# Feed-forward of a gated cross-attention block: the second sum's product goes in front of the third's, and the change from attention to feed-forward is laid out anew on ScalarE, VectorE and GpSimd

### What is the reference?

```python
x = x + jnp.tanh(g_xattn[0]) * attention(_layernorm(x), ctx_4096, ...)
x = x + jnp.tanh(g_ffn[0]) * ffn(_layernorm(x), weight, bias, lora_A, lora_B, starts)

def ffn(x, weight, bias, lora_A, lora_B, lora_start_indices):
    y = jnp.einsum('bsd,od->bso', x, weight) + bias            # 1024 x 1024
    seg = jnp.searchsorted(lora_start_indices, jnp.arange(B), side='right') - 1
    adapter_idx = jnp.clip(seg - 1, 0, lora_A.shape[0] - 1)
    A, Bw = lora_A[adapter_idx], lora_B[adapter_idx]           # rank 16
    lo = jnp.einsum('bsr,bor->bso', jnp.einsum('bsd,brd->bsr', x, A), Bw)
    return y + jnp.where((seg > 0)[:, None, None], lo, 0)
```

### What was edited?

In the feed-forward the order of the products becomes A11, S1, A12, S4, S2, S3, A22. Two PSUM banks stay with their products; the SBUF homes of the activation operands S1 and S3 are exchanged. The eight additions of product copies to the residual rows are put in another order: those that need the second sum come in front of those that need the third. Around the change of stages the work of ScalarE, VectorE and GpSimd is put in other slots: the normalization of pair 0, the splits of the weight operands, the copies of the transposed rows, and the split of the low-rank weight. TensorE transposes the second half of pair 0 in slot 6 instead of slot 7. In all pairs VectorE makes the low parts of S2 and S4 ahead of the last two outputs, and that of S3 behind the split of the low-rank intermediate; GpSimd makes the sum S4 ahead of the last two additions. The program's work is otherwise the same.

```diff
--- before.py
+++ after.py
@@ -43,15 +43,15 @@
 
 
 
-A11, S1, A12, S4, S3, S2, A22 = PRODUCTS = range(7)
-PRODUCT_BANK = (0, 1, 0, 1, 2, 3, 2)
+A11, S1, A12, S4, S2, S3, A22 = PRODUCTS = range(7)
+PRODUCT_BANK = (0, 1, 0, 1, 3, 2, 2)
 SECOND = (A12, S4, A22)
 BLOCK_BANK = (0, 1, 2, 4)
 
 SUMS = (S1, S2, S4, S3)
 ON_TURN = (A11, A12, A22)
 
-ADDITIONS = ((0, 0, None), (1, 1, None), (3, 1, None), (2, 2, None), (3, 2, 2), (1, 3, 1), (2, 3, 3), (3, 3, 4))
+ADDITIONS = ((0, 0, None), (1, 1, None), (3, 1, None), (1, 3, 1), (2, 3, None), (3, 3, 2), (2, 2, 4), (3, 2, 5))
 PRODUCT_MM = KC // 2 * TERMS
 
 Q_STACK_TERMS = (0, 0, 1)
@@ -139,14 +139,14 @@
         self.q_stack = [home(f"q_stack{i}", [P, 4, KC, P], F32R, (156 + 16 * i) * KB) for i in range(2)]
 
         self.w_op, self.w_full = [], []
-        for o, at in zip(PRODUCTS, (92, 156, 108, 172, 124, 140, 60)):
+        for o, at in zip(PRODUCTS, (92, 156, 108, 172, 140, 124, 60)):
             self.w_op.append([home(f"w_op{o}_{t}", [P, KC // 2, HALF], F32R, (at + 8 * i) * KB)
                               for i, t in enumerate(("hi", "lo"))])
             self.w_full.append(home(f"w_full{o}", [P, KC // 2, HALF], F32, (at + 8) * KB))
         self.w_block = {block: home(f"w_block{block[0]}{block[1]}", [P, KC // 2, HALF], F32, at * KB)
                         for block, at in (((0, 1), 156), ((0, 0), 164), ((1, 1), 172), ((1, 0), 180))}
         self.a_op, self.a_full = [], []
-        for o, at in zip(PRODUCTS, (0, 76, 4, 84, 196, 80, 192)):
+        for o, at in zip(PRODUCTS, (0, 196, 4, 84, 80, 76, 192)):
             self.a_op.append([home(f"a_op{o}_{t}", [P, KC // 2, P], F32R, (at + 2 * i) * KB)
                               for i, t in enumerate(("hi", "lo"))])
             self.a_full.append(home(f"a_full{o}", [P, KC // 2, P], F32, (at + 2) * KB))
@@ -332,7 +332,7 @@
 
 
 
-WF_ORDER = (A11, S1, A12, S4, S3, S2, A22)
+WF_ORDER = tuple(PRODUCTS)
 WF_SUMS = (S3, S1, S2, A22)
 WF_BLOCK = {A11: (0, 0), A12: (1, 0), S4: (1, 1)}
 SUM_HOME = {S3: (1, 1), S1: (0, 1), S2: (0, 0), A22: (1, 0)}
@@ -585,8 +585,8 @@
             load_wf(S4)
         if a.at(BATCHES):
             sp.wait_ge(g.o_done, BATCHES * 2 - 1)
+            load_wf(S2)
             load_wf(S3)
-            load_wf(S2)
             sp.wait_ge(g.o_done, BATCHES * 2)
             load_wf(A22)
             store_x1(a + (-1))
@@ -746,8 +746,8 @@
             if s == 2:
                 sum_values(a + (-1), 1)
             turn_probs(*unit_of(a, s - 2))
-            if a.at(BATCHES) and s in (5, 7):
-                turn_x2(Step(0), (s - 5) // 2)
+            if a.at(BATCHES) and s in (5, 6):
+                turn_x2(Step(0), s - 5)
             fill(a, s, 1)
 
     def turn_x2(i, b):
@@ -835,8 +835,8 @@
         product(i, S4)
         lora_up(i, 1)
         turn_x2(i + 1, 0)
+        product(i, S2)
         product(i, S3)
-        product(i, S2)
         turn_x2(i + 1, 1)
         product(i, A22)
         lora_up(i, 2)
@@ -967,11 +967,14 @@
             if a.at(BATCHES):
                 if s in (1, 2):
                     split_wf(A11, s - 1)
-                if s in (3, 4, 5):
+                if s in (3, 4, 7):
                     for h in range(2):
-                        split_wf((S1, A12, S4)[s - 3], h)
-                if s >= 6:
-                    turned_x2(Step(0), s - 6)
+                        split_wf({3: S1, 4: A12, 7: S4}[s], h)
+                if s in (5, 6):
+                    turned_x2(Step(0), s - 5)
+                if s == 6:
+                    act.wait_ge(g.lb_loaded, 3 * DMA)
+                    nc.scalar.activation(m.lb_hi[:, :], m.lb_raw[:, :], ACT.Copy).then_inc(g.lb_hi, 1)
 
     def turned_x2(i, b):
 
@@ -1018,23 +1021,19 @@
     def feed_forward(i):
         if i.at(0):
             turned_high(i, A22)
-            act.wait_ge(g.lb_loaded, 3 * DMA)
-            nc.scalar.activation(m.lb_hi[:, :], m.lb_raw[:, :], ACT.Copy).then_inc(g.lb_hi, 1)
             for o in SUMS:
                 sum_high(i, o)
         copy_part(i, A11)
         if i.at(0):
             for h in range(2):
-                split_wf(S3, h)
+                split_wf(S2, h)
         copy_part(i, S1)
         if i.at(0):
-            for h in range(2):
-                split_wf(S2, h)
+            for o in (S3, A22):
+                for h in range(2):
+                    split_wf(o, h)
         turned_x2(i + 1, 0)
         copy_part(i, S3)
-        if i.at(0):
-            for h in range(2):
-                split_wf(A22, h)
         turned_x2(i + 1, 1)
         turned_high(i + 1, A22)
         for o in SUMS:
@@ -1286,19 +1285,21 @@
                 if s == 1:
                     split_wo(6)
             if a.at(BATCHES):
-                if s in (1, 4):
-                    row_stats2(Step(0), s // 4)
-                    before_norm(Step(0), s // 4)
-                    norm(Step(0), s // 4)
-                if s in (2, 3):
-                    split_wf(A11, s - 2)
-                if s == 4:
+                if s in (1, 2):
+                    row_stats2(Step(0), s - 1)
+                    before_norm(Step(0), s - 1)
+                    norm(Step(0), s - 1)
+                if s in (3, 4):
+                    split_wf(A11, s - 3)
+                if s == 5:
+                    a_low(Step(0), A11)
+                    a_low(Step(0), A12)
+                if s == 6:
                     split_wf(S1, 0)
-                if s == 5:
                     split_wf(A12, 0)
                 if s == 7:
-                    a_low(Step(0), A11)
-                    a_low(Step(0), A12)
+                    dve.wait_ge(g.lb_hi, 1)
+                    nc.vector.tensor_tensor(m.lb_lo[:, :], m.lb_raw[:, :], m.lb_hi[:, :], ALU.subtract).then_inc(g.lb_lo, 1)
                     attended(Step(BATCHES - 1), 1)
 
     def row_stats2(i, b):
@@ -1360,7 +1361,7 @@
         b, h = divmod(q, 2)
         cols = slice(h * HALF, (h + 1) * HALF)
         need(dve, g.f_done, i.n * 4 + q + 1)
-        need(dve, g.added, i.n * 8 + (q + 5 if q else 1))
+        need(dve, g.added, i.n * 8 + (1, 4, 7, 8)[q])
         if i.at(0) and h == 0:
             dve.wait_ge(g.x1_stored[b], BATCHES // 2 * DMA)
         need(dve, g.out_stored[b], i.n * DMA)
@@ -1389,36 +1390,36 @@
     def feed_forward(i):
         if i.at(0):
             a_low(i, A22)
-            for o in (S1, S2, S4):
-                sum_low(i, o)
+            sum_low(i, S1)
             split_wf(S4, 0)
-            dve.wait_ge(g.lb_hi, 1)
-            nc.vector.tensor_tensor(m.lb_lo[:, :], m.lb_raw[:, :], m.lb_hi[:, :], ALU.subtract).then_inc(g.lb_lo, 1)
-        sum_low(i, S3)
+            sum_low(i, S2)
+            sum_low(i, S4)
         row_stats2(i + 1, 0)
         before_norm(i + 1, 0)
         split_u(i, 0)
         split_u(i, 1)
+        if i.at(0):
+            split_wf(S2, 0)
+        sum_low(i, S3)
         norm(i + 1, 0)
         if i.at(0):
             split_wf(S3, 0)
-            split_wf(S2, 0)
         row_stats2(i + 1, 1)
         before_norm(i + 1, 1)
         outputs(i, 0)
         norm(i + 1, 1)
+        if i.at(0):
+            split_wf(A22, 0)
         a_low(i + 1, A11)
         a_low(i + 1, A12)
-        if i.at(0):
-            split_wf(A22, 0)
         second_sum(i)
         outputs(i, 1)
         a_low(i + 1, A22)
         sum_low(i + 1, S1)
+        sum_low(i + 1, S2)
+        sum_low(i + 1, S4)
         outputs(i, 2)
         outputs(i, 3)
-        sum_low(i + 1, S2)
-        sum_low(i + 1, S4)
 
     need(dve, g.c_hi, 1)
     nc.vector.tensor_tensor(m.cT[1][:, :, 0, :], m.cT_raw[:, :, 0, :], m.cT[0][:, :, 0, :],
@@ -1528,10 +1529,10 @@
                 pool.wait_ge(g.projected, ALL_GROUPS)
                 nc.gpsimd.memset(m.lb_raw[:, :], 0.0).then_inc(g.lb_zeroed, 1)
             if a.at(BATCHES):
-                if s in (3, 5):
-                    split_wf((S1, A12)[s // 2 - 1])
-                if s in (1, 4):
-                    inverse_std2(Step(0), s // 4)
+                if s in (3, 4):
+                    split_wf((S1, A12)[s - 3])
+                if s in (1, 2):
+                    inverse_std2(Step(0), s - 1)
                 if s == 6:
                     split_wf(S4)
 
@@ -1551,6 +1552,8 @@
         in0, in1 = {S1: (a21, a22), S3: (a11, a21), S2: (s1, a11), S4: (a12, s2)}[o]
         need(pool, g.x2_full, i.n * 4 + 4)
         need(pool, g.product, i.n * 7 - 7 + o + 1)
+        if i.at(0) and o == S2:
+            pool.wait_ge(g.o_done, BATCHES * 2)
         if o in (S2, S4):
             need(pool, g.s_full, i.n * 4 + SUMS.index(S1 if o == S2 else S2) + 1)
         nc.gpsimd.tensor_tensor(m.a_full[o][:, :, :], in0, in1, ALU.add if o == S1 else ALU.subtract).then_inc(g.s_full, 1)
@@ -1573,24 +1576,24 @@
         if i.at(0):
             for o in SUMS:
                 operand_sum(i, o)
-        for n in range(3):
-            add_part(i, n)
+        add_part(i, 0)
+        if i.at(0):
+            split_wf(S2)
```

(11 more changed lines are left out.)

### What did one profiled run look like?

The page is one execution under the profiler, slowest core; times in us unless marked ns, Lnnn a source line. Parts: engine busy times, 40 slices in busy tenths (PEclk is TensorE's granted clock), DMA queues, the critical chain, the costliest instruction groups (busy, mean ns, idle before and its releaser), DMA issues.

```text
span 1676.7 us, 34237 instructions
## 1 busy us (share of the span) xinstructions
PE 1627.2 (97%) x10948; PEld 1396.5 (83%) x10948; DVE 1040.6 (62%) x1976; ACT 780.3 (47%) x2729; POOL 769.9 (46%) x604
## 2 busy tenths in 40 slices
PE   6899999999999999999999999999988999999998
PEld 5899999999999977777777777777766778778777
DVE  7654444444564466666666666666667676766764
ACT  4222222222222577777777777777763223333332
POOL 4231112211122265555555555555557666576675
PEclk9999999999999999999999999999989999999999
DMA  7765566556875965555555555565652122222221
GB/s 267 236 190 163 182 195 199 163 163 197 278 252 195 289 156 151 150 150 150 150 153 156 154 155 154 154 155 155 172 174 99 59 100 79 72 100 75 75 100 50
DMA packets 158799, 262.76 MB, mean 157 GB/s; under 512 B 18369, under 2 KB 106305, under 8 KB 158242
## 3 DMA queue, kind: packets, MB, share of 16 engines
q1 hardware_dynamic: 158754, 262.17, 52.7%
HBM read 178.20 MB, written 83.92 MB: 156 GB/s over the span
## 4 chain that ended last, share of the span: by engine, by line
PE 77%; DVE 8%; POOL 7%; issue 5%; DMA 2%; ACT 1%; POOLq 0%; DVEq 0%; SPq 0%; ACTq 0%
PE bank L670 31%; PE bank L729 21%; PE bank L694 7%; PE bank L808 7%; PE bank L683 6%; PE bank L710 4%; POOL x L1570 3%; POOL a_full L1556 3%; DVE a_op_lo L1345 2%; DVE stats L1312 1%; PE bank L765 1%; DMA queries<-q_ring_lo 1%; DVE parts L1354 1%; PE bank L824 1%; POOL w_op_lo L1477 0%
## 5 line engine op out<-in xcount | busy, mean ns | idle before, releaser
L932 ACT ACTIVATE probs<-bank,neg_max 128x128 f32<-128x128 f32 x1024 | 362.0, 366 | 185.3 <-DVE neg_max L1229 185.3
L1505 POOL TENSOR_TENSOR probs<-probs,inv_sum 128x512 f32<-128x512 f32 x256 | 266.2, 1040 | 342.2 <-DVE inv_sum L1235 342.2
L670 PE MATMUL bank<-xT_hi,wq_hi 128*128 128x256 f32 x1024 | 293.0, 286 | 8.5 <-DVE q_ring_lo L1118 4.8
L670 PE MATMUL bank<-xT_hi,wq_lo 128*128 128x256 f32 x1024 | 291.5, 285 | 0.0
L670 PE MATMUL bank<-xT_lo,wq_hi 128*128 128x256 f32 x1024 | 291.3, 284 | 0.0
L1483 POOL TENSOR_TENSOR cT_lo<-cT_raw,cT_hi 128x1024 fp32r<-128x1024 f32 x31 | 91.6, 2970 | 340.0 <-ACT cT_hi L884 340.0
L1226 DVE TENSOR_REDUCE row_max<-bank 128x4 f32<-128x512 f32 x256 | 175.6, 686 | 95.3 <-PE bank L683 95.3
L909 ACT ACTIVATE q_ring_hi<-bank,bq_col 128x256 fp32r<-128x256 f32 x128 | 60.6, 474 | 327.3 <-PE bank L670 318.5
L932 ACT ACTIVATION_READ_ACCUMULATOR probs<-bank,neg_max 128x1 f32 x1024 | 207.9, 203 | 0.0
L670 PEld LDWEIGHTS bank<-xT_hi,wq_hi 128*128 128x128 f32 x1024 | 198.3, 194 | 9.2 <-DVE q_ring_lo L1118 5.0
L1570 POOL TENSOR_TENSOR x<-x,parts 128x512 f32<-128x512 f32 x128 | 176.3, 1398 | 58.5 <-ACT parts L1015 52.3
(11 more groups left out here) (121 smaller groups left out, 3556.9 us busy)
## 6 DMA issues: line engine op xcount, KB each, us to landing
q_stack<-queries SPq DMA_DIRECT2D x96, 512.0 KB, 6.8
cT_raw<-in_ctx SPq DMA_DIRECT2D x32, 512.0 KB, 6.9
x_nat<-in_x SPq DMA_DIRECT2D x32, 512.0 KB, 6.6
raw_x<-in_x_t SPq DMA_DIRECT2D x32, 512.0 KB, 6.9
queries<-q_ring_hi SPq DMA_DIRECT2D x64, 256.0 KB, 2.6
queries<-q_ring_lo SPq DMA_DIRECT2D x64, 256.0 KB, 3.2
raw_x<-in_x SPq DMA_DIRECT2D x32, 512.0 KB, 8.6
attended<-x_out SPq DMA_DIRECT2D x32, 512.0 KB, 8.0
```

The lines of the kernel that those rows point to most:

```text
L670: mm = nc.tensor.matmul(out, weights, data, start=(r == 0), stop=(r == GROUP_MM - 1))
L932: ins = nc.scalar.activation(m.probs[s % 4][:, j, :], m.score_ps[s % 2][:, j * P:(j + 1) * P], ACT.Exp, bias=m.neg_max[:, s, j:j + 1], sca ...
L1505: nc.gpsimd.tensor_tensor(m.probs[s % 4][:, :, :], m.probs[s % 4][:, :, :], m.inv_sum[:, s, :].unsqueeze(2).broadcast_to([P, GROUPS, P]), ...
```

### What were the times without the change?

| | before |
|---|---|
| median of 3 runs | 1679.01 us |
| the profiled execution's own time | 1678.57 us |
| its span | 1676.7 us |
| TensorE matmul busy | 1627.2 us (97%) |
| VectorE busy | 1040.6 us (62%) |
| ScalarE busy | 780.3 us (47%) |
| GpSimd busy | 769.9 us (46%) |
| mean granted TensorE clock | 0.993 |

### What happened to the run time?

The edit cost 1.5% of the run time.

The kernel takes 1703.45 us, the median of 4 runs (1702.75 to 1704.37), against 1678.99 us before: 24.5 us or 1.5% slower (ratio 1.0147, 95% interval 1.0135 to 1.0159).

A forecast was written before the change was run, and what follows sets the result against it. TensorE was taken to set the time, leaving only its waits and slow restart to win: 6 + 3 + 4 - 2 + 3.5 = 14.5 us, about 15 us, giving 1664 us, range 1656 to 1672 us.

The forecast's parts named there:

- A steady pair is bound by TensorE, so only its waits can be won: In a steady pair TensorE is busy 25.19 of 25.50 us and sets the time; only its waits can be won.
- The low part of S3 leaves the path to the low-rank intermediate: Later pairs: S3's low part no longer delays the low-rank intermediate; 3.5 of 4.3 us of waits over 14 pairs should go.
- The 7.7 us wait at the change of stages falls to 1.5 us: Change of stages: low parts of A11 and A12 precede two weight splits, so 6 us of TensorE's wait go.
- 4 us less wait in pair 0: Pair 0: earlier splits remove perhaps 4 us of TensorE's waits of 3.3 and 3.7 us.
- 3 us of slow restart less: Change of stages: TensorE idles and restarts at the 1.2 GHz level; most of this goes with the wait, 3 us.
- The charge of 2 us for S1's sum behind the split of S4: Pair 0: the sum S1 waits on GpSimd behind the split of S4, a loss of 2 us.
- The tail stays: The tail keeps five additions behind the second sum's product, so its time does not change.
- my strongest way to slower: S3's copy ends one transpose before A22, outputs wait on GpSimd: 1.2 us in 16 pairs, 19 us, 1683 us; slower 0.04.

### Why was the prediction wrong?

The forecast was 1664 us, 15 us faster, with a chance of 0.04 for slower; the kernel got 24.5 us slower, to 1703.45 us. The main cause is the new order of GpSimd's and VectorE's work in every pair of the feed-forward. The two engines wait for each other in a closed round: normalized rows, low parts of A11 and A12, second sum, additions, sums S1 and S2, low parts, outputs, split of the low-rank intermediate, rows again. Before the change this work took 23.7 us and VectorE waited another 1.74 us for TensorE's product ahead of the second sum; after it the round takes 27.0 us, waits for TensorE nowhere, and sets the pair at 27.04 instead of 25.47 us. 13 steady pairs are 20.4 us and the end 1.6 us of the 24.2 us by which the span grew; 2.2 us lie ahead of them. With the old orders in all later pairs and only the change of stages new, the kernel took 1678.73 us and a pair 25.49 us.

- **A steady pair is bound by TensorE, so only its waits can be won.** This step failed. TensorE was busy 25.19 of 25.50 us, and from that I took it that VectorE (17.47 us busy) and GpSimd (16.84 us) had room for any order. A busy share says nothing of a round between two engines. From VectorE's normalized rows to the second sum there was a slack of 1.74 us, the wait for TensorE's product. From the second sum to the split of the low-rank intermediate there was none: TensorE waited 0.3 us in nearly every pair for that split, and took the next pair's rows 0.2 us after VectorE had finished them (1357.43 and 1357.66 us). I read the 0.3 us as a gain to be had. The new order put 3.3 us on the round; 1.74 us went into the slack and about 1.5 us into every pair. The prediction costed no such round and gave the later pairs 3.5 us of gain.
- **What lengthened the round.** With the products and additions in the old order and nothing else, the kernel took 1691.96 us and a pair 26.38 us (0.66 us less): in the new order three additions instead of one stand on GpSimd between the second sum and the sums S1 and S2, and VectorE waits for them. They are 2.5 us more, but with them gone VectorE waits 1.72 us for TensorE ahead of the second sum. With only the third addition put back in front of the next inverse standard deviation it took 1695.72 us and a pair 26.46 us (0.58 us less): in its new place this addition runs beside VectorE's normalized rows, which take 1.67 instead of 0.81 us. Both together gave 1685.46 us and 25.84 us. The remaining 0.35 us to 25.49 us went when the low parts of S2, S3 and S4 and the sum S4 were put back as well; put back alone, these gave only 0.03 us per pair (1700.95 us), so they cost something only once the other two are gone.
- **The longest wait was not the cause.** After the change TensorE's longest entry is 17.7 us for ScalarE's copy of A11. With the copy put ahead of what it stood behind, the wait went, the wait for the rows grew from 4.5 to 15.4 us in the steady stretch, and the pair stayed at 27.04 us (kernel 1700.17 us). The 2.2 us of span that it gave lie in pair 15 and ahead of pair 2. Only with the products and all these additions back does VectorE wait for TensorE again while this copy is TensorE's one steady wait (0.74 us per pair).
- **The low part of S3 leaves the path to the low-rank intermediate, a gain of 3.5 us.** The mechanism held: the 7.6 us of waits for that intermediate are gone in the kernel after, and with the low parts alone in the old order 4.7 us of them came back. The gain was swallowed, because the round ends later.
- **The 7.7 us wait at the change of stages falls to 1.5 us, since the low parts of A11 and A12 stand in front of the weight splits.** This failed. Only the splits of S1 and A12 went behind. Those of A11 moved from ahead of the second normalized rows, where they took 2.35 us, to behind them, where GpSimd's splits run beside them for 2.3 us and they take 4.49 us, as much as was moved away. The rows take 2.88 us beside GpSimd's splits, as they did before (2.85 us), against 0.81 us without such company. VectorE reaches the low parts at 1248.22 us, and TensorE waits 5.70 us instead of 7.70.
- **4 us less wait in pair 0, and 3 us of slow restart less.** Neither came. The two waits that were named (3.3 us for the low-rank intermediate, 3.7 us for weight splits) are gone, but two new waits, 3.25 us for the rows of pair 1 and 2.82 us for the low part of A11, stand in pair 0, and three groups of eight transposes now take 1.94 to 1.97 us each, instead of one such group before, where a group at full clock takes 1.03 to 1.09 us; the granted clock is 0.91, 0.91 and 0.80 in the three stretches from 1236 to 1300 us, against 0.87, 0.80 and 1.00 in the same stretches before. With the change of stages alone the listed waits of this part sum to 15.7 us, as before the change, and the ratio of the times is 1.0002.
- **The charge of 2 us for S1's sum behind the split of S4** had the right wait and was too large: TensorE waited 1.17 us for S1's low part.
- **The tail stays.** It grew from 25.2 to 26.8 us: A12 waits 1.09 us there, and A22 0.87 us for the copy of S3, as no transpose stands between them in the last pair. That wait of A22 was my strongest way to slower, at 1.2 us in all 16 pairs; that the size per pair came out close (1.57 us) is luck, since in the other pairs the transpose covered this copy, and the loss was in the round. The chance of 0.04 was far too small for a change that put 3.3 us on helpers with 1.74 us of slack.

What stays open: no run places the addition where neither the rows nor a low part runs beside it, and none shows which of the moves in the tails of the pairs holds the last 0.35 us. The trace points at GpSimd's last sum S3, behind which ScalarE copies A11: it ends 11.3 us after the start of the second sum with the other two put back, against 10.3 us before the change.

### What carries over to other kernels?

When a steady loop has TensorE at 99% and two helper engines at 65%, follow the helpers once round before reordering them: add up from one instruction to the same one of the next iteration, over every hand-over, and compare with the period. The helpers' waits for TensorE on that way round are their slack, and each covers only what is added in front of it. A wait of TensorE of a few tenths of a microsecond that comes back in every iteration says that the stretch of helper work that ends in it has no slack. A consumer's longest wait names the place where the round is felt, and removing it only moves the wait if the round stays. An instruction moved to a free place on GpSimd is not free if it lands beside a VectorE instruction on the round.

### What did the runs show of the hardware?

VectorE and GpSimd slowed each other by amounts that decide such a round. A scale-and-shift of 128 x 1024 fp32 in SBUF took 0.81 us alone, 1.67 us beside a GpSimd addition of 1.29 us, and 2.88 us beside GpSimd splits of 128 x 1024. Three subtractions of 128 x 512 with both inputs in SBUF took 5.19 us beside continuous GpSimd additions, where one alone takes 0.69 us; GpSimd's own sum went from 1.29 to 1.74 us in the same stretch. A single subtraction with an addition beside it for part of its time took 1.09 us. Two subtractions of 128 x 1024 took 2.35 us with GpSimd idle and 4.49 us where GpSimd's splits ran beside the first 2.3 us.
